# A nineteenth slot for the scan stage, three slots filled during the drain, and a first store in two halves

## What was changed

The arena keeps its eight slots' room. The nineteenth slot is put together from memory of other use: its x' in `mats`, where the weights of the first stage lie, its W x in `ln0_rows`. For that V, which the scan needs, is copied by ScalarE into the room of the batch-norm partials (`bn_parts`), and other small tiles move as well. Three arena slots (`EARLY`) are loaded by `load_early` while the drain runs, each as soon as the tiles of the first stage in it are no longer used; for that the tiles were put in another order in the arena. The first step's store is issued in two halves. The list of redone steps stays the same.

```diff
-    AHEAD = 10
-    SLOTS = 18
-    REDO = list(range(SLOTS, L - TAIL, 2))
+    AHEAD, EARLY = 10, 3
+    SLOTS = 19
+    REDO = list(range(SLOTS - 1, L - TAIL, 2))
...
-        value_T = sb("value_T", HB * C)
-        small_T = sb("small_T", 4 * C)
-        out_T, rec_T, ffn_T, V_T = (small_T[:, k * C:(k + 1) * C] for k in range(4))
+        assert NC == 2 * N == (HB + 4) * C
+        mats = sb("mats", (HB + 4) * C)
+        value_T, small_T = mats[:, 0:HB * C], mats[:, HB * C:]
+        out_T, rec_T, ffn_T, V_in = (small_T[:, k * C:(k + 1) * C] for k in range(4))
...
         def wx_step(s):
-            return tail[:, (s - L + TAIL) * NC:(s - L + TAIL + 1) * NC] if s >= L - TAIL else slot(s)[:, 0:NC]
+            if s >= L - TAIL:
+                return tail[:, (s - L + TAIL) * NC:(s - L + TAIL + 1) * NC]
+            return ln0_rows[:, :] if s % SLOTS == SLOTS - 1 else slot(s)[:, 0:NC]

         def xp_step(s):
-            return slot(s)[:, NC:2 * NC]
+            return mats[:, :] if s % SLOTS == SLOTS - 1 else slot(s)[:, NC:2 * NC]
...
-        wf, wfs_T, less = (value_T[:, k * C:(k + 1) * C] for k in range(3))
+        V_T, wf, wfs_T, less = (bn_parts[:, k * C:(k + 1) * C] for k in range(4))
...
+            def load_early(s):
+
+                for k in range(TPS):
+                    sp.wait_ge(wx_stored[k], 16 * (s + 1))
+                    sp.wait_ge(xp_stored[k], 16 * (s + 1))
+                if s == AHEAD:
+                    sp.wait_ge(xn_ok, NT)
+                    sp.wait_ge(xt_ok, NT)
+                elif s == AHEAD + 1:
+                    sp.wait_ge(u_ok, NT)
+                    sp.wait_ge(t1_tr, NT)
+                else:
+                    sp.wait_ge(u_tr, NT)
+                    sp.wait_ge(t0_ok, NT)
+                    sp.wait_ge(att_mm, NT)
+                load_wx(s)
+                load_xp(s)
...
                 if m == NT + 4:
                     load_rows()
+                if 0 <= m - NT - 4 < EARLY:
+                    load_early(AHEAD + m - NT - 4)
...
-            for s in range(AHEAD, SLOTS):
+            sp.wait_ge(wf_ok, 1)
+            sp.wait_ge(wf_turned, 2)
+            for s in range(AHEAD + EARLY, SLOTS - 1):
                 load_wx(s)
                 load_xp(s)
+            load_xp(SLOTS - 1)
...
-                    sp.wait_ge(added, TPS * (s + 1))
-                sp.dma_start(columns(out, s), xp_step(s)).then_inc(out_done[s % 4], 16)
+                    sp.wait_ge(added, TPS * (s + 1) if s else 1)
+                if s == 0:
+                    half = [ap[:, 0:N] for ap in (columns(out, s), xp_step(s))]
+                    sp.dma_start(*half).then_inc(out_done[s % 3], 16)
+                    sp.wait_ge(added, TPS)
+                    half = [ap[:, N:2 * N] for ap in (columns(out, s), xp_step(s))]
+                    sp.dma_start(*half).then_inc(out_done[s % 3], 16)
+                else:
+                    sp.dma_start(columns(out, s), xp_step(s)).then_inc(out_done[s % 3], 16)
...
             for t in range(TPS):
                 act.activation(rse_parts[t], rse_rows[t], ACT.Copy).then_inc(rse_cut, 1)
+            act.wait_ge(bn_dve, 1)
+            act.activation(V_T, V_in, ACT.Copy).then_inc(wf_ok, 1)
```

More of the change, by code:

```diff
@@ L76, in metaformer_kernel @@
         ahead = sb("ahead", AHEAD * 2 * NC)
-        arena = sb("arena", (SLOTS - AHEAD) * 2 * NC)
+        arena = sb("arena", (SLOTS - 1 - AHEAD) * 2 * NC)
         arena_at = [0]
@@ L90, in metaformer_kernel @@
         x_tok, x_ch = tile(2), tile(2)
-        (xn,), (xg,), (u,) = (tile() for _ in range(3))
         t0, t1 = tile(2), tile(2)
-        (gate,), (y2,) = (tile() for _ in range(2))
+        (xn,), (xg,), (u,), (gate,), (y2,) = (tile() for _ in range(5))
         rs_bc = wide(2)
@@ L100, in metaformer_kernel @@
         wx = tile(2)
-        assert arena_at[0] * N <= (SLOTS - AHEAD) * 2 * NC
+        assert arena_at[0] * N <= (SLOTS - 1 - AHEAD) * 2 * NC
         key_raw, key_wT, key_g = hid[3], hid[1], hid[2]
@@ L160, in metaformer_kernel @@
         late_first, late_diag_ok, late_row_mm, late_wx_ok = (sem(n) for n in ("late_first", "late_diag_ok", "late_row_mm", "late_wx_ok"))
-        wx_in, xp_in, out_done = sems("wx_in", SLOTS), sems("xp_in", SLOTS), sems("out_done", 4)
+        wx_in, xp_in, out_done = sems("wx_in", SLOTS), sems("xp_in", SLOTS), sems("out_done", 3)
         z_mm, pre_ok, y_ok = sems("z_mm", G), sems("pre_ok", G), sems("y_ok", G)
@@ L168, in metaformer_kernel @@
             sem(n) for n in ("added", "compared", "agreed", "flag_mm", "flag_ok"))
-        seq_in, seq_out, seq_free, seq_z, seq_pre, seq_y, seq_add, seq_zero = (
-            sem(n) for n in ("seq_in", "seq_out", "seq_free", "seq_z", "seq_pre", "seq_y", "seq_add", "seq_zero"))
+        seq_in, seq_out, seq_free, seq_z, seq_pre, seq_y, seq_add = (
+            sem(n) for n in ("seq_in", "seq_out", "seq_free", "seq_z", "seq_pre", "seq_y", "seq_add"))
         LAG = 10
@@ L227, in variances @@
             return both[:, :].rearrange("p (j t) -> p j t", t=2)[:, :, 1]
-        late_wx, late_diag, late_row, late_mm = [xn, xg], [u, gate], [p_u, p_t1], [p_hc, p_hb]
+        late_wx, late_diag, late_row, late_mm = [hid[2], hid[3]], recep, [p_u, p_t1], [p_hc, p_hb]
         def late_rs(k):
@@ L248, in wx_step @@
         def wx_step(s):
-            return tail[:, (s - L + TAIL) * NC:(s - L + TAIL + 1) * NC] if s >= L - TAIL else slot(s)[:, 0:NC]
+            if s >= L - TAIL:
+                return tail[:, (s - L + TAIL) * NC:(s - L + TAIL + 1) * NC]
+            return ln0_rows[:, :] if s % SLOTS == SLOTS - 1 else slot(s)[:, 0:NC]
         def xp_step(s):
-            return slot(s)[:, NC:2 * NC]
+            return mats[:, :] if s % SLOTS == SLOTS - 1 else slot(s)[:, NC:2 * NC]
         RP = SQ + len(REDO)
-        wf, wfs_T, less = (value_T[:, k * C:(k + 1) * C] for k in range(3))
+        V_T, wf, wfs_T, less = (bn_parts[:, k * C:(k + 1) * C] for k in range(4))
+        assert 4 * C <= 6 * BN_EARLY - 3
         rse_rows = [ln0_rows[0:RP, t * N:(t + 1) * N] for t in range(TPS)]
@@ L385, in _ @@
                 if e >= 0 and e + SLOTS < L:
-                    sp.wait_ge(out_done[e % 4], 16 * (e // 4 + 1))
+                    sp.wait_ge(out_done[e % 3], 16 * (len(range(e % 3, e + 1, 3)) + (e % 3 == 0)))
                     load_xp(e + SLOTS)
-            for s in out_done:
-                sp.wait_ge(s, 16 * (L // 4))
+            for k in range(3):
+                sp.wait_ge(out_done[k], 16 * (len(range(k, L, 3)) + (k == 0)))
             sp.wait_ge(flag_ok, 1)
@@ L519, in _ @@
             pe.wait_ge(stats_ok["e"], NT)
-            pe.matmul(banks[6][:, 0:1], V_T, neg_half[:, 0:1], start=True, stop=True).then_inc(wf_turned, 1)
+            pe.matmul(banks[6][:, 0:1], V_in, neg_half[:, 0:1], start=True, stop=True).then_inc(wf_turned, 1)
             def v_y(g, y):
                 pe.matmul(banks[g][:, 0:CH], V_T, y, start=True, stop=True).then_inc(z_mm[g], 1)
+            pe.wait_ge(wf_ok, 1)
             pe.wait_ge(bn_ok, NT)
@@ L579, in _ @@
             with pe.If_eq(ok, 0):
-                pe.wait_ge(seq_zero, 1)
+                pe.wait_ge(added_dve, TPS + 1)
                 pe.matmul(banks[5][:, 0:B], V_T, seq_y_buf[:, :], start=True, stop=True).then_inc(seq_z, 1)
@@ L830, in _ @@
             with dve.If_eq(ok, 0):
-                dve.memset(seq_y_buf[:, :], 0.0).then_inc(seq_zero, 1)
+                dve.memset(seq_y_buf[:, :], 0.0).then_inc(added_dve, 1)
                 with dve.Fori(0, CH // SEQ_CH) as t:
@@ L1064, in _ @@
             pool.wait_ge(bn_ready, 1)
-            pool.wait_ge(wf_ok, 1)
+            pool.wait_ge(wf_ok, 2)
             pool.tensor_tensor(wf[:, :], wf[:, :], bn_scale[:, 0:1].to_broadcast([C, C]), ALU.mult).then_inc(wf_scaled, 1)
```

## What the kernel has to compute

```python
def block(x):                                # x: (4, 128, 128, 128), 65536 tokens of 128 channels
    t = ln0(tokens(x)); y1 = ln1(t)
    t = t + (sigmoid(y1) * y1) @ W_out.T
    w = ln2(t) @ W_whiten.T
    k = square(relu(w @ W_key.T))            # 512 hidden
    return t + sigmoid(w @ W_recep.T) * (k @ W_value.T)

x = x + (block(transposed(z)) back + block(z))   # z: layer norm over channels
t = tokens(x)
Wx = batch_norm(layer_norm(t) @ W.T) * gamma + beta   # statistics over all tokens
y = 0
for s in range(tokens):                      # sequential over the 16384 tokens of an image
    y = sigmoid(Wx[:, s] + y @ V.T); ys[s] = y
out = t + ys
```

## Baseline

| | before |
|---|---|
| time, median of 3 (range) | 1517.92 us (1517.05 to 1518.53) |
| the profiled execution: its time, its span | 1518.35 us, 1516.5 us |
| busy share of PE, DVE, ACT, POOL | 98%, 89%, 88%, 75% |
| DMA, last five slices of 38 us | 374, 418, 419, 415, 341 GB/s (194 in the slice before) |
| granted clock of PE, mean | 0.988 |
| `ahead<-x_prime` (x40), `arena<-x_prime` (x24), 512 KB: issue to landing | 6.4 us, 8.4 us |
| `out<-ahead` (x40), 512 KB | 7.2 us |

### One profiled run, no edit

The page is one execution under the profiler, slowest core; times in us unless marked ns, Lnnn a source line. Parts: engine busy times, 40 slices in busy tenths (PEclk is TensorE's granted clock), DMA queues, the critical chain, the costliest instruction groups (busy, mean ns, idle before and its releaser), DMA issues.

```text
span 1516.5 us, 33269 instructions
## 1 busy us (share of the span) xinstructions
PE 1479.7 (98%) x6567; PEld 1020.9 (67%) x6567; DVE 1343.0 (89%) x5705; ACT 1341.0 (88%) x2751; POOL 1133.8 (75%) x1070
## 2 busy tenths in 40 slices
PE   4999999999999999999999999999999999799998
PEld 3666666666666666666666666666666666477775
DVE  5899999999999999999999999999999997696548
ACT  4999999999999999999999999999999997586567
POOL 7777777777777777777777777777777775359887
PEclk6999999999999999999999999999999999999999
DMA  3455545555545555455554455666676554599998
GB/s 108 130 156 168 165 153 154 153 166 166 148 159 153 165 166 154 154 156 160 166 157 154 155 159 180 208 204 213 210 219 190 188 179 152 194 374 418 419 415 341
DMA packets 126949, 296.73 MB, mean 196 GB/s; under 512 B 21620, under 2 KB 21748, under 8 KB 126904
## 3 DMA queue, kind: packets, MB, share of 16 engines
q1 hardware_dynamic: 126184, 295.39, 59.0%
q10 hardware_dynamic: 720, 0.86, 0.2%
HBM read 194.98 MB, written 101.20 MB: 195 GB/s over the span
## 4 chain that ended last, share of the span: by engine, by line
PE 93%; DVE 3%; DMA 1%; POOL 1%; issue 1%; ACT 1%; ACTq 0%; SPq 0%; DVEq 0%; POOLq 0%
PE bank L434 29%; PE bank L413 11%; PE bank L418 10%; PE bank L420 10%; PE bank L419 10%; PE bank L425 7%; PE bank L489 7%; PE bank L524 6%; PE bank L551 2%; PE bank L552 2%; DVE bank L773 1%; PE bank L536 1%; DVE ahead L815 0%; DMA arena<-in_whiten 0%; ACT arena L884 0%
## 5 line engine op out<-in xcount | busy, mean ns | idle before, releaser
L434 PE MATMUL bank<-arena,value_T 128*128 128x512 f32 x1024 | 481.5, 592 | 0.4 <-DVE arena L727 0.4
L1044 POOL TENSOR_TENSOR arena<-arena,ln_rows 128x512 f32<-128x512 f32 x128 | 164.9, 1288 | 231.5 <-ACT arena L884 231.5
L592 DVE BATCH_NORM_STATS2 st<-arena 128x6 f32<-128x128 f32 x1536 | 317.1, 273 | 12.2 <-POOL arena L1047 5.9
L418 PE MATMUL bank<-y_hi,key_lo 128*128 128x512 f32 x512 | 323.7, 632 | 0.0
L434 PEld LDWEIGHTS bank<-arena,value_T 128*128 128x128 f32 x1024 | 183.9, 190 | 134.1 <-issue 122.6
L413 PE MATMUL bank<-ident,arena 128*128 128x128 f32 x1536 | 233.2, 275 | 10.3 <-ACT arena L891 7.8
L1005 POOL TENSOR_TENSOR rs_b<-veps_b,neg_half 128x8 f32<-128x8 f32 x130 | 214.2, 1648 | 10.2
L884 ACT ACTIVATE arena<-arena,shift,rs_a 128x128 f32<-128x128 f32 x512 | 209.9, 483 | 12.2 <-DVE shift L656 9.9
L413 PEld LDWEIGHTS bank<-ident,arena 128*128 128x128 f32 x1536 | 187.9, 142 | 47.9 <-ACT arena L891 14.8
L891 ACT ACTIVATE arena<-arena,shift,rs_a 128x128 f32<-128x128 f32 x512 | 210.1, 484 | 1.8 <-DVE shift L672 1.8
L1029 POOL TENSOR_TENSOR rs_a<-veps_a,neg_half 128x8 f32<-128x8 f32 x121 | 198.2, 1638 | 13.8 <-POOL veps_a L1025 6.5
(11 more groups left out here) (178 smaller groups left out, 3060.3 us busy)
## 6 DMA issues: line engine op xcount, KB each, us to landing
arena<-rs_rows SPq DMA_DIRECT2D x130, 512.0 KB, 4.9
arena<-in_x_t SPq DMA_DIRECT2D x128, 256.0 KB, 4.8
arena<-in_x_c SPq DMA_DIRECT2D x128, 256.0 KB, 5.2
x_prime<-arena SPq DMA_DIRECT2D x128, 256.0 KB, 2.0
w_x<-arena SPq DMA_DIRECT2D x128, 256.0 KB, 5.0
ahead<-x_prime SPq DMA_DIRECT2D x40, 512.0 KB, 6.4
out<-ahead SPq DMA_DIRECT2D x40, 512.0 KB, 7.2
arena<-x_prime SPq DMA_DIRECT2D x24, 512.0 KB, 8.4
```

The costliest lines, as they stand in the source:

```text
L418: pe.matmul(bank, lo, m_hi, start=True, stop=False)
L434: return pe.matmul(p_kv[:, :], value_T[:, j * C:(j + 1) * C], hid[j], start=(j == 0), stop=(j == HB - 1))
L592: s_ = dve.bn_stats(st[k][:, 6 * j:6 * j + 6], tile[:, j * C:(j + 1) * C])
```

## On the chip

The edit cost 0.64% of the run time.

| | before | after |
|---|---|---|
| time, median (range), 4 runs each | 1518.18 us (1517.05 to 1518.53) | 1527.72 us (1526.78 to 1528.46) |
| ratio | | 1.0064 (95%: 1.0052 to 1.0077) |
| the profiled execution: its time, its span | 1518.35 us, 1516.5 us | 1527.97 us, 1526.1 us |
| mean granted clock | 0.988 | 0.988 |

The kernel is 0.64% slower, 9.5 us, and lies outside the predicted range. Where the time goes is seen by cutting both traces at the same three events: the start of VectorE's long aggregate of the early partials (`bn_mv`, the last thing before the drain's waits), the first sigmoid of the warm-up (`zero_warm`), and VectorE's closing addition (`ahead`, x2).

The account below looks back on a forecast made before the run. The prediction took the scan's chain of waits through TensorE and VectorE, not the full DMA engines, as the bound. All terms were 0 us except 0.4 us lost in the drain: 1517.9 + 0.4 = 1518.3 us, range 1514.8 to 1520.9.

Parts of the forecast that it names:

- The scan stage is bound by compute: Scan stage: TensorE and VectorE set the chain, with no transfer in it; 7.5 us of transfer moved forward counts 0 us.
- The nineteenth slot, the halved first store and the copy of V: Scan start and drain: one 1.25 us load less, first store about 1.3 us earlier, extra ScalarE copy; 0 us.
- The queue order protects most of the drain: Drain: early loads around the round trip of rows, mostly shielded by queue order; 0.4 us lost.
- The first megabyte: Drain: early load going ahead of the write of rows, 2.5 us of transfer, mostly protected by queue order.
- The other two megabytes: Drain: early loads coming right behind the read of rows, 2.5 us each, mostly protected by queue order.
- The strongest way to the other side: Scan stage: saturated transfers hold compute back unnamed in the chain; half of 7.5 us comes off the end, 1514.2 us.
- the term that was thought small: Drain: the loss from early loads around the round trip of rows, estimated at 0.4 us.
- That SyncE was held up by the new waits: Drain: SyncE, held by the early loads' waits, issues the stores late; 1526 to 1528 us with waits kept; no chance given.

## Review

### Why the prediction was wrong

The main cause: the three slots (3 MB of x' and W x) loaded during the drain, the end of the first stage, delay the drain's own small transfers, on which the scan waits. With all else of the change kept and no slot loaded early, the kernel took 1519.09 us against 1518.08 us before (ratio 1.0009, interval 0.9999 to 1.0018) and against 1527.72 us with the change. In the profiled executions the time from VectorE's long aggregate of the statistics (`bn_mv`) to the first sigmoid of the warm-up (`zero_warm`) was 20.58 us before, 30.56 us with the change and 20.57 us without the early loads.

Point by point:

- *The scan stage is bound by compute, so 7.5 us of transfer taken out of its start are worth 0 us.* Held. The DMA share in 20 us of the warm-up and first steps fell from 1.00 to 0.65, and a pair of steps took 6.17 us as before. From the first sigmoid to VectorE's closing addition it took 1.0 us less, 180.36 us in place of 181.38. That gain lies in the first 88 matmul records (21.93 against 22.95 us); the rest of the stretch took 158.43 us in both. It goes with TensorE's clock and not with the transfers: the granted clock stood at 0.50, 1.2 GHz, for about the first 5.4 us of the warm-up before and for about 3.1 us after, and with only the last two slots early, 2 MB moved as well, there was no gain (181.36 us).
- *The nineteenth slot, the halved first store and the copy of V are worth 0 us.* Held within the measurement: with these three and no slot loaded early the kernel took 1519.09 us against 1518.08 us, ratio 1.0009, and the interval (0.9999 to 1.0018) holds 1.
- *The queue order protects most of the drain from the early loads; 0.4 us lost.* This is the step that failed: in place of 0.4 us the drain lost 10.0 us by the profile. It was wrong in two places.
  - The first megabyte, ahead of the drain's write of rows, was priced by its bytes, 2.5 us. But just ahead of it stand four loads of norm rows, each 17 rows of 2 KB, 34 KB. With the first slot alone loaded early the kernel took 1522.18 us; with the same slot and 1 row in place of 17 it took 1518.86 us. The trace of the change has 12 packets of 2 KB a microsecond while those rows are loaded, which is 25 GB/s; 4 x 34 KB at that rate are 5.6 us (an estimate from these numbers). What is left of the loads behind them then runs at a DMA share of 0.06 to 0.10, about one engine of sixteen, from 1310 to 1314 us. Only after that the small write lets the read of rows go (1314.96 us, before 1310.69) and a store of x' (256 KB, issued at 1307.42 us, 7.70 us in the chain) lets GpSimd write its last sum (1315.33 us, before 1311.39). So the reading is that one DMA engine carried the rows and came late to its share of everything behind them. By the Trainium skill, "DMA: Bandwidth & Descriptors", section "Why a DMA increments its semaphore by 16 and not by 1", a transfer issued this way is split over the largest count up to 16 that divides the slowest dimension on both of its sides, which for 17 rows is one engine; the trace agrees, with its share of one in sixteen.
  - The other two megabytes stand behind the read of rows, as the forecast said, but ahead of the last stores of W x (256 KB each). In this kernel VectorE waits until such a store has landed before it writes its next product into the buffer. The forecast looked at the read and not at the stores, which landed within about 3 us before (issued 1316.19, buffer used at 1319.26) and took 8.63 us after. With these two slots alone loaded early the kernel took 1525.03 us, 5.9 us over the kernel with none. Issued by ScalarE on a queue of its own, where they went out just before the read of rows, they still cost about half: 1522.23 us. The read of rows then landed after 9.4 us, before after 4.7. By the Trainium skill, "DMA: Bandwidth & Descriptors", section "Issuing engines are not separate DMA queues", all issuers' transfers run on the same 16 engines and interleave; the trace agrees, with those 9.4 us.
- *The strongest way to the other side, that the full DMA engines hold compute back somewhere, 1514.2 us.* It didn't occur: with the share down to 0.65 a pair of steps still took 6.17 us. The danger lay in the term that was thought small.

That SyncE was held up by the new waits was a rival and falls: with the waits in place and the six transfers issued later the kernel took 1519.1 us.

What stays open: from the closing addition to the end the changed kernel takes 13.46 us where it was 12.66 us. Without the early loads it is 13.8 us, so they are not the cause; but with two slots loaded on ScalarE's queue, and all else of the change kept, it is 12.72 us. So it is not shown that these 0.8 us belong to the change; each figure is of one execution. How much of the two later slots' cost is the order in one queue and how much the shared engines was not separated. That one engine carries the rows was tested by taking rows away, not by spreading them over more engines; that was not tried.

### What to carry to other kernels

A stretch in which the DMA engines look half empty isn't free room if the transfers in it are small and waited for: before loads are moved there, list what is issued behind them, stores that free a buffer included, and price their landing times, not their bytes. A DMA share of about one sixteenth while everything waits points to one engine with a backlog: look ahead of it for a transfer that may run on one engine, here the loads of 17 rows. And a full DMA share is no reason to relieve it where the chain of waits has no transfer in it, as in this scan stage.

### What the runs showed of the hardware

- Four loads of 34 KB were worth more than 1 MB. The early megabyte alone cost 3.1 us (1522.18 against 1519.09 us), and nothing once those loads had 2 KB each (1518.86 us).
- A stretch at one engine's share was in the kernel before as well, only shorter and with work of the other engines beside it (share 0.06 at 25 GB/s, 1306 to 1307 us). There it was 4.5 us from the start of the write of rows to the issue of their read; with 1 row in place of 17, and the first slot loaded early, it was 3.3 us.

```profile
1306.00:1307.00 1.00, 0.87 (x2) 0.49 (x3) 1.00 (x4) 1.00 (x3) 0.84 (x1) 1.00 0.06 25
```

- A second queue didn't shield the small transfers: with 2 MB on ScalarE's queue, a 512 KB read on SyncE's, with no early load ahead of it in its own queue, took 9.4 us to land; it took 4.1 to 5.0 us in the kernels that had the loads behind it in the same queue or none.
- TensorE's clock in the warm-up differed by kernel, and the first 88 matmul records with it. Before, TensorE was idle from 1319.1 us, the granted clock fell to 0.50 (1.2 GHz) at about 1321.8, and it came back in the slice 1328 to 1329 us, 5.4 us into the warm-up. After, TensorE was idle from 1324.0, the clock fell at about 1325.9, and it came back in the slice 1336 to 1337, 3.1 us into the warm-up. First the slice before, then the one after (granted clock the third number from the right):

```profile
1328.00:1329.00 1.00, 1.00 (x5) 0.82 (x4) 0.70 (x2) 0.48 (x1) 0.00 (x0) 0.69 0.84 250
...
1336.00:1337.00 1.00, 1.00 (x6) 0.82 (x5) 0.91 (x2) 0.58 (x2) 0.00 (x0) 0.95 1.01 373
```

  2.3 us fewer at half the clock agree with the 1.0 us by which the first 88 matmul records were shorter. With only the last two slots early the warm-up was at 0.50 until about 5.5 us in and took 22.97 us, as before. With only the first slot early its first matmul still had the full clock; about 0.9 us later the clock fell to 0.50 for 3.4 us, and the 88 records took 22.03 us. The gain does not go with the length of the idle time ahead of the warm-up: that was 10 us with the last two slots early (5.5 us at 0.50), 9 us with the change (3.1 us), and 4 us before (5.4 us). What decides it was not isolated.
